# New issue orders, PSUM banks and waits for all engines of a four-layer attention and transform kernel

**Trace summary.** The page is one execution under the profiler, slowest core; times in us unless marked ns, Lnnn a source line. Parts: engine busy times, 40 slices in busy tenths (PEclk is TensorE's granted clock), DMA queues, the critical chain, the costliest instruction groups (busy, mean ns, idle before and its releaser), DMA issues.

```text
span 157.7 us, 3715 instructions
## 1 busy us (share of the span) xinstructions
PE 149.7 (95%) x1405; PEld 114.7 (73%) x1405; DVE 104.8 (66%) x265; ACT 108.7 (69%) x261; POOL 50.1 (32%) x115
## 2 busy tenths in 40 slices
...
## 3 DMA queue, kind: packets, MB, share of 16 engines
...
## 4 chain that ended last, share of the span: by engine, by line
PE 71%; DVE 16%; ACT 5%; POOL 4%; issue 2%; DVEq 0%; ACTq 0%
PE psum L658 9%; PE psum L647 8%; PE psum L626 7%; DVE nmax L1148 6%; PE psum L573 4%; PE psum L553 3%; PE psum L685 3%; PE psum L699 3%; ACT pT L907 3%; PE psum L728 3%; PE psum L669 2%; PE psum L721 2%; PE psum L720 2%; PE psum L518 2%; PE psum L737 2%
## 5 line engine op out<-in xcount | busy, mean ns | idle before, releaser
L1148 DVE TENSOR_REDUCE nmax<-psum 128x4 f32<-128x1024 f32 x32 | 38.3, 1217 | 6.7 <-PE psum L626 6.7
L907 ACT ACTIVATE pT<-psum 128x1024 f32<-128x1024 f32 x32 | 31.6, 1027 | 4.7 <-PE psum L647 4.4
L626 PE MATMUL psum<-qk 16*128 16x256 f32 (+1 forms) x256 | 18.1, 397 | 0.0
L647 PE MATMUL psum<-qk 32*128 32x256 f32 (+1 forms) x256 | 18.0, 398 | 0.1
L332 POOL COPY zE<-zE 128x17 f32<-128x17 f32 x8 | 1.6, 198 | 46.1 <-ACT zE L924 46.1
L658 PE MATMUL psum<-pT,vaug_all 128*32 128x256 f32 x256 | 16.0, 383 | 0.0
L626 PEld LDWEIGHTS psum<-qk 16*128 16x128 f32 (+1 forms) x256 | 11.7, 184 | 4.4 <-DVE nmax L1148 1.5
L647 PEld LDWEIGHTS psum<-qk 32*128 32x128 f32 (+1 forms) x256 | 11.6, 184 | 3.9 <-issue 1.6
L326 POOL TENSOR_TENSOR rstd<-vare,half 128x1 f32<-128x1 f32 x16 | 9.5, 591 | 14.7 <-DVE vare L1101 14.7
L382 POOL TENSOR_SCALAR mv<-mv 128x1 f32<-128x1 f32 x16 | 6.0, 375 | 24.7 <-DVE mv L1088 24.6
L658 PEld LDWEIGHTS psum<-pT,vaug_all 128*32 128x32 f32 x256 | 7.3, 109 | 6.4 <-issue 2.2
(11 more groups left out here) (160 smaller groups left out, 352.5 us busy)
## 6 DMA issues: line engine op xcount, KB each, us to landing
...
qk<-stage_all SPq DMA_DIRECT2D x16, 8.0 KB
...
```

The lines of the kernel that those rows point to most:

```text
L626: last = mm(bank[(b0, b1)[j // 2] + j % 2][:, u * TOK:(u + 1) * TOK], at[:, u, 0, :], at[:, :, 1, :], start=True, stop=True)
L647: last = mm(bank[(b0, b1)[j // 2] + j % 2][:, m * TOK:(m + 1) * TOK], at[:, m, 1, :], at[:, :, 0, :], start=True, stop=True)
L907: go(pT[g](i)[:, 2 * k:2 * k + 2].rearrange("p j m t -> p j (m t)"), pair(home["st", g, i][k]), ACT.Exp).then_inc(s["exp" + "EO"[g]], 1)
L1148: v.tensor_reduce(nmax2(i)[:, g, 2 * k:2 * k + 2, :], pair(home["sm", g, i][k]).rearrange("p j (u m) -> p j u m", u=TILES), AX.X, ALU.max, ...
```

**Timings so far.**

| | before |
|---|---|
| median of 3 runs | 159.8 us |
| lowest, highest | 159.28, 163.81 us |
| span of the profiled execution | 157.7 us |
| TensorE busy | 149.7 us, 95% |
| VectorE busy | 104.8 us, 66% |
| ScalarE busy | 108.7 us, 69% |
| GpSimd busy | 50.1 us, 32% |
| chain that ended last | TensorE 71%, VectorE 16%, ScalarE 5%, GpSimd 4% |
| granted TensorE clock | 1.00 |

**Computes.**

```python
theta = (jnp.einsum('bhwc,cd->bhwd', x, w_theta) + b_theta).reshape(b, loc, c8)
phi = maxpool2x2(jnp.einsum('bhwc,cd->bhwd', x, w_phi) + b_phi).reshape(b, down, c8)
g = maxpool2x2(jnp.einsum('bhwc,cd->bhwd', x, w_g) + b_g).reshape(b, down, c2)
attn = jax.nn.softmax(jnp.einsum('bnd,bmd->bnm', theta, phi), axis=-1)
x = x + (jnp.einsum('bnm,bmd->bnd', attn, g) @ w_o + b_o) * sigma          # layer 0

x = x + attention(group_norm32(x), wq, wk, wv, wo, one head of 128)        # layer 1

xn = _group_norm(x, gn_scale, gn_bias)                                     # layer 2: 8 heads of 16
q, k, v = jnp.split(qkv, 3, axis=1)
scores = jax.nn.softmax(jnp.einsum('bcq,bck->bqk', q, k) * hd ** (-0.5), axis=-1)
o = jnp.einsum('bqk,bck->bqc', scores, v)
x = jnp.einsum('bhwc,cd->bhwd', o, w_out) + b_out + skip

xh = _dht2d(x)                                                             # layer 3: transform,
xn = jnp.roll(jnp.flip(xh, axis=(1, 2)), shift=(1, 1), axis=(1, 2))        # block MLP, shrink, transform
y = two block-diagonal layers of xh and xn, with relu
y = jnp.sign(y) * jax.nn.relu(jnp.abs(y) - SPARSITY)
return _dht2d(y) / (W * C) + x
```

**Change tried.** The lists of calls of all five engines are replaced by others, TensorE's with new banks and new marks. The helper functions, the tiles, the transfers and the number of instructions of each kind stay as they are. The lists come from a search that reckons with a drain where TensorE's tiling changes. The diff is cut to the loads and stores, the starts of the lists, and the middle of TensorE's list; the rest is of the same kind.

```diff
             load_rest()
             load_table(sp.dma_start, 3)
             load_table(sp.dma_start, 4)
-            spread(0, 1); spread(0, 0); spread(1, 0); spread(1, 1); spread(2, 0); spread(2, 1); spread(3, 1)
-            spread(3, 0); spread(4, 0); spread(4, 1); spread(5, 0); spread(5, 1); spread(6, 1); spread(6, 0)
-            spread(7, 0); spread(7, 1); store(0); store(1); store(2); store(3); store(4); store(5); store(6); store(7)
+            spread(0, 1); spread(0, 0); spread(1, 0); spread(1, 1); spread(2, 1); spread(2, 0); spread(3, 0)
+            spread(3, 1); spread(4, 1); spread(4, 0); spread(5, 1); spread(5, 0); spread(6, 0); spread(6, 1)
+            spread(7, 1); spread(7, 0); store(0); store(1); store(2); store(3); store(4); store(5); store(6)
+            store(7)
             sp.wait_ge(s["stored"], 16 * IMAGES)
...
-            fill()
-            pg_out(0); phi_out(0); pg_out(1); phi_out(1); pg_out(2); scaled1(0); pg_out(3, ("gw_ps", 1)); phi_out(2)
...
+            fill(); pg_out(0); pg_out(1); phi_out(0); phi_out(1); pg_out(2); phi_out(2); pg_out(3, ("gw_ps", 1))
+            phi_out(3); bias_wide(); scaled1(0); scaled1(1); scaled1(2); pg_out(4); scaled2(0); mean_square(0, 1)
...
-            keep_clock(11, 7); proj0(0, 0); proj0(1, 1); proj0(2, 2); s0(0, 0); proj0(3, 3); s0(1, 1); gwm(0, 4)
-            gwm(1, 5); gwm(2, 0, ("p0", 1)); p0t(0, 2, ("theta", 3)); fold_biases(6); o0(0, 2); s0(2, 1, ("p0", 2))
...
-            sm(2, 0, 6, 4, ("expE", 3)); pv(1, 0, 0); qk1(7, 2); zm(0, 3, ("qkO", 5))
-            sm(3, 0, 6, 0, ("nmaxE", 5), ("oTE", 2)); v1m(7, 2, ("q1", 8)); s1(7, 3); nt(2, 2, ("v1", 8))
-            sm(3, 1, 6, 4, ("nmaxE", 7)); pv(1, 1, 2, ("stage", 3)); am(0, 0, ("nmaxE", 8)); o1(5, 1)
-            st(2, 1, 2, 6, ("oTO", 2), ("nmaxO", 7)); ot(1, 0, ("aneg", 1)); ym(0, 4, ("nmaxO", 8)); x2t(1, 5)
-            nt(3, 0, ("on", 2)); gm2(5); ont(1); v3(0, 4); st(2, 0, 6, 2, ("expO", 6))
-            sm(4, 1, 0, 4, ("xn2", 6), ("stage", 4)); qk2(5, 6, ("expE", 5)); v2m(4, 7)
-            st(3, 0, 0, 2, ("nmaxO", 9), ("expE", 6)); o2(1, 7, ("vaug", 5)); p1t(6, 6, ("qkO", 6))
-            st(3, 1, 0, 4, ("expE", 7), ("nmaxO", 10)); zm(1, 7); o1(6, 6); sm(4, 0, 0, 2, ("expO", 7))
-            pv(2, 1, 4, ("expO", 8)); pv(2, 0, 7, ("z", 2)); sm(5, 0, 4, 0, ("oTO", 3), ("nmaxE", 9)); ot(2, 7)
-            gm2(6); am(1, 2, ("nmaxE", 10)); p1t(7, 3); nt(4, 4, ("nmaxE", 11)); pv(3, 0, 5); o1(7, 6, ("xn2", 7))
-            qk2(6, 4, ("stage", 5)); ym(1, 7, ("on", 3)); st(4, 1, 0, 2); x2t(2, 4, ("qkO", 7)); gm2(7); ont(2)
-            pv(3, 1, 7, ("yneg", 2)); st(4, 0, 4, 0, ("onT", 3)); sm(5, 1, 6, 2, ("oTO", 4), ("xn2", 8))
-            o2(2, 4, ("expE", 9)); qk2(7, 5); sm(6, 0, 6, 0, ("nmaxO", 11), ("expE", 10)); zm(2, 4)
-            pv(4, 1, 2, ("nmaxO", 12)); sm(6, 1, 6, 4, ("nmaxE", 13), ("z", 3)); nt(5, 3); v2m(5, 0, ("nmaxE", 14))
-            pv(4, 0, 3, ("stage", 6)); sm(7, 1, 6, 0, ("nmaxO", 13), ("vaug", 6))
-            st(5, 0, 4, 2, ("nmaxO", 14), ("oTO", 5)); ot(3, 6, ("nmaxO", 15)); v3(1, 7); x2t(3, 4, ("expE", 11))
-            am(2, 5); om(0, 7, ("s3", 2)); om(1, 6, ("on", 4)); ont(3); nt(6, 7, ("xout", 1))
-            st(5, 1, 2, 0, ("expE", 12)); sm(7, 0, 6, 4, ("stage", 7), ("aneg", 3)); o2(3, 2, ("expO", 11)); v2m(6, 3)
-            st(6, 0, 6, 0, ("nmaxE", 15), ("expO", 12)); ot(4, 3, ("vaug", 7)); zm(3, 2); ym(2, 4, ("nmaxE", 16))
-            v2m(7, 3, ("on", 5)); nt(7, 5); st(6, 1, 0, 6, ("expE", 14)); pv(5, 0, 2, ("z", 4))
-            pv(6, 0, 4, ("yneg", 3)); pv(5, 1, 5, ("stage", 8)); st(7, 0, 2, 0, ("vaug", 8))
-            st(7, 1, 4, 6, ("oTO", 6)); x2t(4, 2, ("expE", 15)); ot(5, 3); ont(4); pv(6, 1, 4, ("expO", 15))
-            pv(7, 0, 3, ("on", 6)); pv(7, 1, 5); o2(4, 4, ("oTO", 7)); ot(6, 3); x2t(5, 5, ("oTO", 8))
...
+            keep_clock(11, 0); proj0(0, 0); proj0(1, 1); proj0(2, 2); proj0(3, 3); s0(0, 0); gwm(0, 4)
+            gwm(1, 1, ("theta", 2)); s0(1, 5); gwm(2, 6); s0(2, 2); fold_biases(7); gwm(3, 0, ("p0", 1))
...
+            st(1, 0, 6, 2, ("x3", 1), ("expO", 3)); qk2(4, 0, ("expO", 4)); qk1(7, 1); sm(2, 0, 4, 6, ("expE", 3))
+            pv(1, 0, 2); pv(1, 1, 1, ("q1", 8)); sm(3, 0, 4, 2, ("oTE", 2), ("nmaxE", 5)); nt(2, 6); zm(0, 7)
+            s1(7, 0, ("qkE", 5)); v1m(7, 1, ("oTO", 2)); sm(3, 1, 6, 4, ("z", 1), ("nmaxE", 7)); am(0, 1, ("v1", 8))
+            o1(5, 2, ("nmaxE", 8)); ot(1, 3); st(2, 1, 6, 0, ("p1", 8), ("aneg", 1)); x2t(1, 4, ("nmaxO", 8))
+            ym(0, 5); nt(3, 6, ("expO", 5)); gm2(5); ont(1); v2m(4, 3); st(2, 0, 0, 6, ("stage", 4))
+            sm(4, 1, 4, 2, ("onT", 2), ("xn2", 6)); p1t(6, 0, ("expE", 5)); qk2(5, 1)
+            st(3, 0, 6, 4, ("expE", 6), ("nmaxO", 9)); o2(1, 2, ("nmaxO", 10)); pv(2, 0, 3)
+            st(3, 1, 0, 6, ("expE", 7)); zm(1, 3, ("oTE", 3)); o1(6, 2); sm(4, 0, 4, 0, ("expO", 7))
+            pv(2, 1, 3, ("z", 2)); gm2(6); p1t(7, 6); ot(2, 3); am(1, 4, ("nmaxE", 9)); v3(0, 5)
+            sm(5, 0, 6, 0, ("p1T", 8), ("nmaxE", 10)); nt(4, 3, ("on", 3)); o1(7, 2, ("xn2", 7))
+            qk2(6, 3, ("stage", 5)); x2t(2, 5, ("s3", 1)); ym(1, 4); ont(2); st(4, 1, 6, 0, ("nmaxE", 12)); gm2(7)
+            pv(3, 1, 5, ("onT", 3)); pv(3, 0, 3, ("qkO", 7)); st(4, 0, 6, 0, ("expO", 10))
+            sm(5, 1, 2, 4, ("yneg", 2), ("oTO", 4)); o2(2, 6, ("expE", 9)); qk2(7, 7)
+            sm(6, 0, 0, 2, ("nmaxO", 11), ("expE", 10)); nt(5, 6); v2m(5, 4); ot(3, 7, ("qkE", 8))
+            zm(2, 6, ("stage", 6)); sm(6, 1, 4, 0, ("vaug", 6), ("nmaxE", 13)); pv(4, 0, 6, ("z", 3))
+            pv(4, 1, 7, ("on", 4)); st(5, 0, 2, 4, ("nmaxO", 13)); sm(7, 1, 6, 0, ("oTO", 5), ("nmaxO", 14))
+            am(2, 2, ("expE", 11)); ot(4, 3); nt(6, 4, ("expE", 12)); x2t(3, 5); v3(1, 6, ("nmaxO", 15))
+            om(0, 4, ("stage", 7)); ont(3); st(5, 1, 0, 6, ("s3", 2), ("nmaxO", 16))
+            sm(7, 0, 4, 2, ("onT", 4), ("on", 5)); v2m(6, 0, ("expO", 11)); o2(3, 1)
+            st(6, 0, 6, 4, ("nmaxE", 15), ("expO", 12)); nt(7, 0, ("vaug", 7)); x2t(4, 2); ym(2, 3); ont(4)
+            st(6, 1, 6, 0, ("stage", 8), ("x3", 4)); pv(5, 0, 4, ("expE", 14)); pv(5, 1, 2, ("onT", 5))
+            st(7, 0, 6, 4, ("oTE", 6)); pv(6, 0, 2, ("oTO", 6)); pv(6, 1, 3, ("yneg", 3))
+            st(7, 1, 0, 6, ("expE", 15)); o2(4, 3, ("oTO", 7)); om(1, 4, ("expE", 16)); ot(5, 2, ("oTE", 7))
+            zm(3, 3, ("x3", 5)); v2m(7, 4, ("xout", 2)); zm(4, 5); x2t(5, 3, ("z", 4)); ot(6, 0); ont(5); pv(7, 1, 2)
+            pv(7, 0, 1); v3(2, 5, ("z", 5)); x2t(6, 4); o2(5, 0, ("on", 7)); am(3, 3); ont(6); ot(7, 5, ("s3", 3))
...
-            theta(0); theta(1); exp0(0); theta(2); gw(0); p0c(0); exp0(1); theta(3); exp0(2); p0c(1); gw(1)
-            values_scores(); theta(4); theta(5); q1(0); gw(2); v1(0); exp0(3); p0c(2); theta(6); gw(3); exp1(0); q1(1)
...
+            theta(0); theta(1); theta(2); exp0(0); exp0(1); theta(3); gw(0); p0c(0); gw(1); p0c(1); exp0(2); exp0(3)
...
-            pool0(0); pool0(1); scale_w0(); nmax0_out(0); pool0(2); sum0_out(0); inv0_out(0); p0_scaled(0)
-            nmax0_out(1); pool0(3); sum0_out(1); bias_sums(); x1_out(0); moments(0, 1); mean(0, 1); inv0_out(1)
...
+            pool0(0); pool0(1); pool0(2); scale_w0(); nmax0_out(0); pool0(3); nmax0_out(1); sum0_out(0); inv0_out(0)
...
```

More of the change, by code:

```diff
@@ L392, in score_shift @@
                 last.then_inc(s["nb1"], 1)
-            fill()
-            pg_out(0); phi_out(0); pg_out(1); phi_out(1); pg_out(2); scaled1(0); pg_out(3, ("gw_ps", 1)); phi_out(2)
-            bias_wide(); scaled1(1); scaled1(2); mean_square(0, 1); phi_out(3); inverse_deviation(0, 1); scaled2(0)
-            pg_out(4); pg_out(5); mlp_sums(); mean_square(1, 1); score_shift(0); inverse_deviation(1, 1); phi_out(4)
-            mean_square(2, 1); inverse_deviation(2, 1); phi_out(5); scaled2(1); pg_out(6); score_shift(1)
@@ L399, in _ @@
[L399 to L408, removed]
@@ L409, in _ @@
-            z_difference(4); z_sum(4); wrap(5); z_sum(5); z_difference(5); wrap(6); z_sum(6); z_difference(6); wrap(7)
-            z_sum(7); z_difference(7)
+            fill(); pg_out(0); pg_out(1); phi_out(0); phi_out(1); pg_out(2); phi_out(2); pg_out(3, ("gw_ps", 1))
+            phi_out(3); bias_wide(); scaled1(0); scaled1(1); scaled1(2); pg_out(4); scaled2(0); mean_square(0, 1)
+            phi_out(4); mean_square(1, 1); inverse_deviation(0, 1); pg_out(5); phi_out(5); inverse_deviation(1, 1)
@@ new lines, in _ @@
+            mlp_sums(); mean_square(2, 1); pg_out(6); score_shift(0); phi_out(6); scaled2(1); inverse_deviation(2, 1)
+            mean_square(3, 1); score_shift(1); scaled2(2); inverse_deviation(3, 1); mean_square(0, 2); score_shift(2)
+            inverse_deviation(0, 2); mean_square(4, 1); pg_out(7); mean_square(1, 2); inverse_deviation(4, 1)
+            phi_out(7); x2b_out(0); inverse_deviation(1, 2); score_shift(3); mean_square(2, 2)
```

(137 more changed lines are left out.)

26 lines of the change are left out of this document (added).

**Effect.** Change in run time: -3.4%.

| | before | after |
|---|---|---|
| median | 159.72 us (4 runs) | 154.0 us (4 runs) |
| lowest to highest | 159.28 to 163.81 us | 153.39 to 154.7 us |
| ratio, 95% interval | | 0.9658 [0.9622, 0.9694] |
| span of the profiled execution | 157.7 us | 152.3 us |
| TensorE busy | 149.7 us | 146.1 us |

Of the four executions before, the one of 163.81 us counts as a slow one and is left out of the ratio. A second measurement of the same kernel gave a ratio of 0.9639 [0.9579, 0.9699].

What follows compares the result with a forecast made beforehand. TensorE was taken to bound the kernel almost from end to end. From 159.8 us, 1.0 us of waits and 0.2 us of tiling changes gave 158.6 us; new waits made 158.9 us likeliest, range 157.2 to 161.2 us.

Steps and rivals of the forecast that it cites:

- TensorE's list bounds the kernel: Whole kernel: TensorE is busy 149.7 us of a 157.7 us span, so only idle time or drains can be removed.
- the span less the busy time, 8.0 us, holds all the waits that can be saved: Whole kernel: all of TensorE's idle time is 8.0 us, of which 1.0 us before the first matmul is not touched.
- 3 to 4 us of waits stood between the first and the last matmuls: Between TensorE's first and last matmuls: an estimated 3 to 4 us of waits, new orders removing perhaps 1 us.
- the changes of tiling bring about 0.2 us: Across TensorE's list: about 73 changes of tiling before and 72 after, so about 1 x 0.23 us saved.
- the 0.23 us that it read as the price of a change: Four transposes, then row-tiled scores: 0.66 us start to start, against 0.43 us before a whole-array matmul, 0.23 us more.
- calls placed closer behind what feeds them would wait more: At `phi_out(0)`, `pv` and `ot`: waits of some 0.3 us each in ten places; slower by over 2% had chance 0.07.
- The sum for this side: Whole kernel, if closely placed calls wait some 0.3 us each in ten places: about 162.5 us.

**Why the prediction was wrong.**

The main cause of the 5.7 us is that TensorE waits less for the other engines and for loads. The stretch from the first `proj0` matmul to the last three `om` calls fell by 5.48 us, from 149.80 to 144.32 us. With every wait satisfied ahead and at the full clock, TensorE's two lists take 138.5 and 137.7 us for it. So waits cost 11.3 us before and 6.6 us after: 4.7 of the 5.48 us are waits, and 0.8 us is the list itself.

The prediction took four steps.

- That TensorE's list bounds the kernel, and that only lost time on it can be gained: right. Time put on the list stays to the end, and time taken off it stays off for the most part. When one GpSimd addition, the one that makes the `zsum` of image 1, was moved late in the kernel after, TensorE lost 1.6 us at 92 us and the median rose from 154.0 to 155.68 us. When the same addition was moved early in the kernel before, a wait of 1.16 us went and the median fell from 159.54 to 158.62 us.
- That the span less the busy time, 8.0 us, holds all the waits that can be saved: this step failed. The busy time is no bound, as the same 1405 matmuls were drawn as 149.7 us before and as 146.1 us after. A matmul that starts late is hidden under the drawn duration of the one ahead as long as the delay is short. Compared call by call with its list alone at the full clock, the kernel before lost at least 0.04 us at 58 places, 10.9 us in all; at 46 of them, worth 5.4 us, no idle time over 0.1 us is drawn. After the change there are 35 such places with 6.5 us, 29 of them and 3.6 us without such idle time.
- That 3 to 4 us of waits stood between the first and the last matmuls and about 1 us of them would go: this term was mis-sized, because of the step before. The idle time drawn there is indeed 4.0 us, and 1.8 us of it went. But the waits were 11.3 us, and 4.7 us went. The rows of the waits give only their visible part, and in some places a late input costs more than its own delay, since the call that waited also runs about 0.10 us longer (0.25 us for `gm2`, the matmul that follows a mean square, and not 0.14 us).
- That the changes of tiling bring about 0.2 us: too small by some 0.4 us, which is little beside the miss. The 73 and 72 changes that it counted are 74 and 72; without the small nmax transposes, which the rows show to be no change of tiling, they are 64 and 61. In the lists alone, the calls beside a change take 8.8 us longer than the shortest calls of their kind before and 8.2 us after, so 0.6 of the 0.8 us stands there. Of the 0.23 us that it read as the price of a change, 0.13 us was a wait: the same step takes 0.66 us in the whole kernel and 0.53 us in the list alone.

The gain is spread over the whole kernel rather than won at one place. Losses against the list alone at the full clock, by the list's own time from the first `proj0`:

| us of the list alone | 0-20 | 20-40 | 40-60 | 60-80 | 80-100 | 100-120 | 120-141 |
|---|---|---|---|---|---|---|---|
| lost before, us | 4.4 | 1.1 | 0.7 | 1.6 | 1.5 | 1.4 | 0.6 |
| lost after, us | 3.1 | 1.2 | 0.2 | 0.8 | 0.5 | 0.8 | 0.0 |

The largest single loss before was the 1.16 us ahead of `am(1)`, the TensorE call that reads the `zsum` of image 1. GpSimd could have begun that addition 3.6 us earlier, at 92.4 us and not at 96.0 us, but ran a mean square first, which itself waited 1.46 us for VectorE, and then two calls of `x2b_out` of 0.9 us each. After, `z_sum(1)` stands ahead of the two `x2b_out` and nothing is lost there. In return the kernel after has a loss of 0.8 us that was not there before, at the wait for a load ahead of `fold_biases`.

The prediction feared that calls placed closer behind what feeds them would wait more. That came about in single places: the drawn wait of the first `s0`, whose `phi_out(0)` now stands behind a second `pg_out`, grew from 0.20 to 0.35 us. On the whole it did not, as the places with a loss went from 58 to 35. The sum for this side does not quite add up either: ten waits of 0.3 us on top of the 158.9 us that it held likeliest give 161.9 us and not 162.5 us.

Which engine's new order brings how much stays open; one engine's list could not be exchanged alone, since it waits for the orders of the others, and it was not tried in another way. What the new banks do apart from the order was not tried either.

The Trainium skill, "Perfetto Trace Analysis", on the lifecycle of a Tensor Engine instruction, says that the end of a matmul in a profile is estimated from its size and is not measured. The traces agree: 3.6 us of busy time went with no instruction gone.
